# A new instruction order on four engines for the first two thirds of a fused decoder layer

**Profile.** One profiled execution on the slowest core, in us unless ns is written; L12 is line 12 of the kernel. 1 busy time (PEld: TensorE's weight loads), 2 busy tenths in 40 slices (PEclk: granted clock), 3 DMA queues, 4 the chain that ended last, 5 costly groups with the idle time before them and its releaser, 6 DMA issues.

```text
span 363.7 us, 5740 instructions
## 1 busy us (share of the span) xinstructions
PE 284.2 (78%) x1518; PEld 212.9 (59%) x1518; DVE 224.8 (62%) x488; ACT 230.7 (63%) x456; POOL 200.4 (55%) x381
## 2 busy tenths in 40 slices
PE   1277457575696797998998999498699999999950
PEld 1255225242474585776877677376488888888640
DVE  4699999999386669849856764433344444444420
ACT  3789877968366696877867766434455555555440
POOL 2465867758556257566746847534344444444542
PEclk9998759695599999999999999989999999999995
DMA  7999968762983621013002201201411111100000
GB/s 235 391 388 386 249 116 165 148 142 71 190 164 73 114 71 47 11 47 118 0 31 87 61 29 60 87 29 58 117 44 49 54 58 35 55 31 24 29 8 0
DMA packets 17406, 37.02 MB, mean 102 GB/s; under 512 B 1503, under 2 KB 1631, under 8 KB 17376
## 3 DMA queue, kind: packets, MB, share of 16 engines
q0 software_dynamic: 6496, 15.74, 18.6%
q1 hardware_dynamic: 10880, 20.92, 17.2%
HBM read 26.68 MB, written 10.76 MB: 103 GB/s over the span
## 4 chain that ended last, share of the span: by engine, by line
PE 36%; issue 8%; POOL 6%; ACT 6%; DVE 5%; DMA 5%; POOLq 0%; DVEq 0%; ACTq 0%; SPq 0%
PE bank_m L1316 4%; PE bank_m L1320 4%; PE bank_m L1317 4%; PE bank_z L1316 3%; PE bank_z L1317 3%; PE bank_z L1320 3%; DMA sorted_rows<-r,place 3%; PE bank_y L1316 3%; PE bank_y L1317 3%; PE bank_y L1320 3%; PE bank_tr L1285 2%; DMA rows<-sorted_rows 2%; PE bank_q L1285 2%; POOL n_d L313 2%; POOL x L353 1%
## 5 line engine op out<-in xcount | busy, mean ns | idle before, releaser
L312 POOL TENSOR_SCALAR n_v<-n_dev 128x1 f32<-128x1 f32 (+1 forms) x46 | 9.8, 214 | 66.1 <-ACT x L642 28.1
L1316 PE MATMUL bank_y<-c_hi,h_hi 128*128 x76 | 31.6, 416 | 3.5 <-issue 1.8
L1316 PE MATMUL bank_z<-c_hi,a_hi 128*128 x76 | 32.6, 429 | 2.2 <-ACT a_hi L610 2.0
L1316 PE MATMUL bank_m<-f_hi,m_hi 128*128 128x512 f32 x76 | 31.8, 419 | 1.7 <-ACT m_hi L610 1.7
L930 DVE TENSOR_TENSOR act_z<-bank_z,act_z 128x512 f32<-128x512 f32 x19 | 13.1, 691 | 32.2 <-ACT act_z L624 31.9
L1317 PE MATMUL bank_z<-c_lo,a_hi 128*128 x76 | 31.5, 414 | 0.0
L358 POOL DMA_INDIRECT out<-r,token_of x19 | 20.7, 1088 | 19.5 <-ACT r L649 16.4
L1317 PE MATMUL bank_y<-c_lo,h_hi 128*128 x76 | 30.1, 396 | 0.0
L1317 PE MATMUL bank_m<-f_lo,m_hi 128*128 128x512 f32 x76 | 30.1, 396 | 0.0
L313 POOL TENSOR_TENSOR n_d<-n_v,minus_half 128x1 f32<-128x1 f32 (+1 forms) x46 | 27.7, 603 | 3.8
L353 POOL TENSOR_TENSOR x<-x,bias_b 128x512 f32<-128x512 f32 x19 | 24.6, 1296 | 6.8 <-PE bank_q L1285 6.4
(11 more groups left out here) (205 smaller groups left out, 856.4 us busy)
## 6 DMA issues: line engine op xcount, KB each, us to landing
f_sum<-in_factors POOLq DMA_DIRECT2D x7, 1024.0 KB, 9.4
rows<-sorted_rows SPq DMA_DIRECT2D x19, 256.5 KB, 2.8
xs<-in_x SPq DMA_DIRECT2D x8, 512.0 KB, 6.5
c_stage<-in_ctx_t SPq DMA_DIRECT2D x4, 1024.0 KB, 14.3
sorted_rows<-pad_row SPq DMA_DIRECT2D x1, 1539.0 KB, 20.5
w_stage<-in_wf_t SPq DMA_DIRECT2D x1, 1024.0 KB, 8.9
w_stage<-in_wi_t SPq DMA_DIRECT2D x1, 1024.0 KB, 11.1
w_stage<-in_wg_t SPq DMA_DIRECT2D x1, 1024.0 KB, 13.2
```

Source lines behind the costliest of these rows:

```text
L1316: t.matmul(bank[:], hi[:, c, :], w_hi(c), start=(c == 0), stop=False)
```

**Old kernel.**

| what | value |
|---|---|
| median of three runs | 368.54 us (367.43 to 371.08) |
| the profiled execution | 365.52 us, span 363.7 us |
| TensorE matmul busy | 284.2 us, 78% |
| ScalarE busy | 230.7 us, 63% |
| VectorE busy | 224.8 us, 62% |
| GpSimd busy | 200.4 us, 55% |
| granted TensorE clock, mean | 0.928 of full |

**Task.**

```python
x = layernorm(x + attn(x))              # x: 4 x 512 x 512
x = layernorm(x + experts(x, tok, ctx)) # ctx: 4 x 512 x 512
x = layernorm(x + ffn(x))
# attn: q(.) = ternary weights, 8-bit activations
i = q(x, Wi); f = sigmoid(q(x, Wf)); i = silu(i) * (1 - f)
h = scan over tokens: h = f * h + i
return q(rmsnorm(q(x, Wg)) * g_w * h * sigmoid(h), Wo)
# experts: one of four per token, chosen by its id; Wg = Wu = Wd = ctx[e]
y = (silu(x @ c.T) * (x @ c.T)) @ c.T
# ffn
einsum('btd,rde->bte', x, factors) / sqrt(8) + bias   # 8 factors of 512 x 512
```

**Change tried.** Every engine's list is permuted from its first step to the last group's piece; the tail is left as it is. No step is added or taken away, and tile shapes, buffers, banks, the order of SyncE's loads and the conditions inside each step stay. Turns 1 to 4 are now written out singly. Group 4's projections stand around the first `transpose_a` and `up`, and slots 1 and 2 enter in that stretch as well. The sixteen subtractions of `low_of_ctx`, before in runs of 6, 6 and 4, and the sixteen copies of `high_of_ctx`, before in runs of 4, are placed one to three at a time between other steps. Turns 5 to 7 keep a loop with another order, and the piece for the last group too. A few waits that stood between steps are written as constants.

TensorE, before and after, at the seam:

```diff
-                for turn in range(1, MERGE + 1):
...
-                    project_back(p)
-
+                silu_h_by_token(3)
+                project_f(4)
                 transpose_a(0)
+                project_i(4)
                 up(0)
-
-                for turn in range(MERGE + 1, N_GROUPS):
+                project_g(4)
+                transpose_h(0)
+                pe.wait_ge(s.oqt, 3)
+                transpose_x(5)
+                spread_max(5)
+                pe.wait_ge(s.o, GT * MERGE)
+                down(0)
+                transpose_a(1)
...
+                for turn in range(MERGE + 2, N_GROUPS):
```

VectorE at the same place:

```diff
-                    low_of_ctx(range(6 * turn - 6, min(6 * turn, N_EXPERTS * KC)))
-                    residual_1(p)
-
+                low_of_ctx([12])
+                residual_1(2)
+                output(3, 0)
+                low_of_ctx(range(13, 15))
+                output(3, 1)
+                rescale_f(4, 0)
+                max_x(5, 0)
+                low_of_ctx([15])
+                rescale_f(4, 1)
                 low_a(0)
-
-                for turn in range(MERGE + 1, N_GROUPS):
+                rescale_i(4, 0)
+                max_x(5, 1)
+                max_o(3, 0)
```

GpSimd in the loop of one group and two slots:

```diff
                     token_of_row(n + 1)
+                    store(n - 3)
                     power_1(p)
-                    if n >= 2:
-                        store(n - 2)
-                    add_bias(n - 1)
                     power_2(n)
                     scatter_rows(p)
-                    if is_group(g + 2):
-                        power_x(g + 2)
+                    store(n - 2)
```

TensorE in the piece for the last group:

```diff
-                after(pe, s.tml, n - 2)
+                pe.wait_ge(s.tml, n - 2)
                 transpose_o(p)
+                up(n)
+                project_back(p)
+                transpose_h(n)
                 pe.wait_ge(s.oqt, p + 1)
                 transpose_m(n - 2)
-                up(n)
-                project_back(p)
+                down(n)
+                transpose_a(n + 1)
+                transpose_m(n - 1)
                 mix(n - 2)
-                transpose_h(n)
-                transpose_a(n + 1)
-                down(n)
-                transpose_m(n - 1)
                 up(n + 1)
```

More of the change, by code:

```diff
@@ L446, in _ @@
[L446 to L449, removed]
-                for turn in range(MERGE + 1, N_GROUPS):
-                    g, p, n = turn, turn - 1, 2 * turn - LEAD
+                scale_o(0)
+                weight_ready(W_O)
+                scale_g(1)
+                power_x(3)
+                number_rows(0)
+                power_1(0)
+                add_factor(2)
+                pool.wait_ge(s.padded, 16)
@@ new lines, in _ @@
+                scatter_rows(0)
+                scale_o(1)
+                add_factor(3)
+                scale_g(2)
+                power_x(4)
+                number_rows(1)
+                power_1(1)
+                add_factor(4)
+                scale_o(2)
+                scatter_rows(1)
+                scale_g(3)
+                power_x(5)
+                add_factor(5)
+                number_rows(2)
+                power_1(2)
+                scatter_rows(2)
+                token_of_row(0)
@@ new lines, in _ @@
+                scale_o(3)
+                quantise_o(3)
+                add_factor(6)
+                power_2(0)
+                token_of_row(1)
+                add_bias(0)
+                scale_g(4)
+                power_x(6)
+                number_rows(3)
+                add_factor(7)
+                power_1(3)
+                token_of_row(2)
+                power_2(1)
+                scatter_rows(3)
+                for turn in range(MERGE + 2, N_GROUPS):
+                    g, p, n = turn, turn - 1, 2 * turn - LEAD
+                    number_rows(p)
@@ L653, in _ @@
                 a.activation(warm[:], ones[:, 0:1], ACT.Silu).then_inc(s.warm, 1)
-                for g in range(2):
-                    square_x(g, 0)
-                    square_x(g, 1)
+                square_x(0, 0)
+                square_x(0, 1)
+                square_x(1, 0)
+                square_x(1, 1)
                 weight_sum(W_F)
+                weight_sum(W_I)
                 x_by_channel(0)
                 max_row(0)
-                weight_sum(W_I)
                 weight_ready(W_F)
@@ L662, in _ @@
                 weight_sum(W_G)
+                weight_sum(W_O)
                 weight_ready(W_I)
                 tanh_f(0, 0)
+                forget(0, 0)
+                weight_ready(W_G)
+                silu_i(0, 0)
+                square_x(2, 0)
+                square_g(0, 0)
+                x_by_channel(1)
                 tanh_f(0, 1)
[L666 to L669, removed]
                 silu_i(0, 1)
+                high_of_ctx(0, range(0, 1))
@@ L671, in _ @@
+                max_row(1)
                 forget(0, 1)
-                square_g(0, 0)
+                silu_h(0, 0)
+                square_x(2, 1)
                 square_g(0, 1)
[L674 to L678, removed]
-                silu_h(0, 1)
[L680 to L709, removed]
@@ L711, in _ @@
-                square_1(MERGE - 1)
-                high_a(0)
-                norm_1(MERGE - 1)
-                for turn in range(MERGE + 1, N_GROUPS):
+                silu_h(0, 1)
+                square_o(0, 0)
+                square_o(0, 1)
+                tanh_f(1, 0)
+                high_of_ctx(0, range(1, 4))
+                tanh_f(1, 1)
+                square_g(1, 0)
+                silu_i(1, 0)
+                forget(1, 0)
+                forget(1, 1)
+                x_by_channel(2)
@@ new lines, in _ @@
+                high_of_ctx(1, range(0, 1))
+                weight_ready(W_O)
+                silu_i(1, 1)
+                o_by_channel(0)
+                square_g(1, 1)
+                max_row(2)
+                silu_h(1, 0)
+                high_of_ctx(1, range(1, 3))
+                square_x(3, 0)
+                square_x(3, 1)
+                square_1(0)
+                high_of_ctx(1, range(3, 4))
+                silu_h(1, 1)
+                square_x(4, 0)
+                norm_1(0)
@@ new lines, in _ @@
+                square_o(1, 0)
+                square_g(2, 0)
+                square_o(1, 1)
+                square_g(2, 1)
+                tanh_f(2, 0)
+                high_of_ctx(2, range(0, 2))
+                tanh_f(2, 1)
+                x_by_channel(3)
+                silu_i(2, 0)
+                forget(2, 0)
+                silu_i(2, 1)
+                forget(2, 1)
+                o_by_channel(1)
+                high_of_ctx(2, range(2, 3))
+                max_row(3)
+                square_x(4, 1)
@@ new lines, in _ @@
+                high_of_ctx(2, range(3, 4))
+                high_of_ctx(3, range(0, 1))
+                silu_h(2, 0)
+                silu_h(2, 1)
+                square_x(5, 0)
+                high_of_ctx(3, range(1, 2))
+                square_1(1)
+                square_o(2, 0)
+                square_o(2, 1)
+                tanh_f(3, 0)
+                norm_1(1)
+                silu_i(3, 0)
+                high_of_ctx(3, range(2, 3))
+                silu_i(3, 1)
+                tanh_f(3, 1)
@@ new lines, in _ @@
+                forget(3, 0)
+                forget(3, 1)
+                square_x(5, 1)
+                square_g(3, 0)
+                x_by_channel(4)
+                o_by_channel(2)
+                square_g(3, 1)
+                silu_h(3, 0)
+                max_row(4)
+                silu_h(3, 1)
+                square_1(2)
+                high_of_ctx(3, range(3, 4))
+                square_o(3, 0)
+                high_a(0)
+                norm_1(2)
+                square_x(6, 0)
@@ new lines, in _ @@
+                square_x(6, 1)
+                silu_i(4, 0)
+                silu_z(0)
+                tanh_f(4, 0)
+                square_o(3, 1)
+                square_g(4, 0)
+                high_h(0)
+                square_g(4, 1)
+                x_by_channel(5)
+                silu_i(4, 1)
+                tanh_f(4, 1)
+                high_a(1)
+                square_2(0)
+                o_by_channel(3)
+                norm_2(0)
+                silu_z(1)
+                max_row(5)
@@ L716, in _ @@
+                forget(4, 0)
+                high_h(1)
+                forget(4, 1)
+                high_m(0)
+                high_a(2)
+                square_1(3)
+                silu_h(4, 0)
+                silu_h(4, 1)
+                square_2(1)
+                norm_1(3)
+                norm_2(1)
+                for turn in range(MERGE + 2, N_GROUPS):
                     g, p, n = turn, turn - 1, 2 * turn - LEAD
                     silu_z(n - 1)
+                    square_o(p, 0)
+                    high_h(n - 1)
+                    tanh_f(g, 0)
+                    square_g(g, 0)
+                    square_o(p, 1)
```

(205 more changed lines are left out.)

234 lines of the change are left out of this document (77 added, 157 removed).

**Estimate beforehand.** VectorE was taken to set the pace while only attention groups run, TensorE from about 105 us. Idle stretches of 6.7 + 7.2 + 4.1 + 4.8 = 22.8 us, about half won (12 us), gave 356.5 us, range 350 to 364 us.

**After the run.** Change in run time: -7.4%.

In the comparison the changed kernel took 341.99 us (median of four, 341.6 to 343.8) against 369.8 us; the ratio is 0.9264, with an interval of 0.9199 to 0.933. Timed again beside the experiments, the kernel before had a median of 369.04 us (19 runs), which makes the gain 27 to 28 us. The traced executions are 340.3 and 363.7 us long, 23.4 us apart: the traced one of before is a little shorter than its timed ones.

The account below looks back on a forecast made before the run.

Parts of the forecast that it names:

- While only attention groups run, VectorE is full: Between 50 and 75 us VectorE is busy 24.47 of 25 us, so no order of its list can shorten that stretch.
- The seam: Where the first slot follows attention-only work: VectorE idles 2.07 and 4.63 us, to be filled by groups 3 and 4, 6.7 us.
- TensorE's idle 7.2 and 4.1 us: TensorE's idle time to win: 7.2 us from 105 to 145 us, then 2.0 and 2.1 us in the two following stretches.
- little is left: GpSimd scattering a group before storing a slot brings rows earlier, but with TensorE 94 to 95% busy gains little.
- The last piece: Last group's piece: TensorE waits 1.26 and 3.52 us, 4.8 us together; the second moves behind a product not needing it.
- the sum: Idle time to win over all stages: 6.7 + 7.2 + 4.1 + 4.8 = 22.8 us.
- I expect about half: Of the 22.8 us of idle time, about half, 12 us, was expected to be won.
- the three reasons for the cut: Idle time overlaps on both engines, the first `up` comes behind some 3 us more VectorE steps, some waits only move.
- the overlap at the seam: Idle time where the first slot begins overlaps on both engines, so it can't all be won; no separate size given.
- The strongest way to the other side: First `up` slips, rows return later, TensorE runs the first merged turn at half clock: some 8 us lost, about 371 us.

**Why the prediction was wrong.**

The prediction was 356.5 us, in a range of 350 to 364 us; the kernel takes 342.0 us. The direction was right, the size was not.

- **The main cause.** TensorE sets the pace from the first slot on, and the new lists took away most of its idle time. From the end of the first slot's first product to that of the first tail slot it was idle for 21.8 us before and is for 5.7 us now; its busy time there fell by 8.3 us more, half of it since group 4's work was done earlier, the rest, by the traces, at waits that are gone and at a clock that no longer falls behind them. (Below, up(n) is the first product of slot n.) With only the front new (all up to the first turn with two slots) the kernel takes 364.0 us; with the loop of turns 5 to 7 new as well, 350.3 us; with the last group's piece too, 342.0 us. Added in this order, the front is worth 5.0 us of the 369.0 us, the loop 13.8 us and the piece 8.3 us. Which moves in the loop make its share is only partly shown: one of them is GpSimd's order, below.

- **While only attention groups run, VectorE is full, so nothing is won there.** This held, as far as the runs tell. The first product ends at 100.8 us before and 100.2 us after. With the sixteen subtractions and copies back in runs the kernel takes 344.1 us, at most some 2 us more.

- **The seam: 6.7 us of VectorE's idle time, won by group 4's work ahead of the first product.** The size was near (up(2) ends 8.3 us earlier) and the reason incomplete. With just that work moved in the old kernel the time stayed at 367.6 us against 369.0, since TensorE then waited 5.27 us for the next slots' rows. The traces show what else the change did: group 2 is scattered 2.4 us earlier than in the kernel before (97.56 against 99.93 us), and the next 1 MB of factors is issued behind the loads of rows and not ahead of them. Neither of the two was tried alone.

- **TensorE's idle 7.2 and 4.1 us from 105 to 225 us, of which "little is left" for GpSimd's order to win where TensorE is 94 to 95% busy.** The second half of this failed. Turns 5 to 7 (from up(2) to up(8)) got shorter by 8.0 us, of 93.5: 5.6 us of idle time and 2.4 us of busy time for the same work. GpSimd's order is a strong lever: with the slot's store back ahead of the group's scatter the changed kernel takes 349.9 us, 7.9 us more. The store waits for ScalarE's last step of the turn, and the scatter behind it goes 3.4 us late.

- **The last piece: 4.8 us in two waits, the longer one ended by a product moved ahead of it.** The mechanism was right and the size short. That one move in the old piece brings 3.7 us (350.3 to 346.6 us), of which some 1.4 us are the clock: after the wait of 3.52 us TensorE's granted clock was 0.70 for the next 4.8 us, which the sum left out. The piece and the first tail slot behind it gained 8.7 us, because four more waits of 0.8 to 1.5 us (for low parts, high parts and the hidden product) weren't in the sum either.

- **"I expect about half", 12 of 22.8 us.** This is the step that put the time outside the range. As much as the whole sum was won: 25.0 us in the traces up to the first tail slot, 23.4 us in all, 27 to 28 us by the medians. That it came so near is in part luck, as only 16.1 us of it are idle time of TensorE and 8.3 us are busy time. By stage, the seam and what follows won 11.2 us up to up(3) (149.0 us before), where the sum had 13.9 us up to 145 us; the rest of turns 5 to 7 won 5.1 us for 4.1; the piece and the first tail slot 8.7 us for 4.8. So of the three reasons for the cut, the overlap at the seam took some 3 us at most. The first product did start 1.1 us later, behind VectorE's longer list, but its matmuls took 0.39 us at full clock in place of 0.63, and it ended 0.6 us earlier; that gain in clock was not foreseen. And few waits moved elsewhere. They did move where the lists were changed in one stage or on one engine. With only the front new, a lead of 6.1 us at up(2) is 2.7 us at up(3) and 1.3 us at up(11). TensorE waits 3.63 us in turn 5, since ScalarE's old list copies the factors early and their last load lands at 127.7 us. That wait is not the whole reason: with these copies later in the list the time was 363.9 us, no different within its spread.

- **The strongest way to the other side, a late first product and half clock in the first merged turn.** It did not come in the changed kernel. From 100.2 us on the granted clock is 1.00 in each stretch up to the end of the last piece. The mechanism is real, though. With only group 4's first work moved in the old kernel, the wait of 5.27 us is followed by a granted clock of 0.70 from 114 to 121 us. With only the front new it is 0.93 in turn 5, and four matmuls take 1.91 us in place of 1.09. The Trainium skill (TensorE: Matmul & The Clock Gate, "Part 1: The HAM clock gate") gives two levels, 1.2 and 2.4 GHz; the two durations differ by 1.75 times, nearly that.

**What to carry to other kernels.**

When a change reorders the lists of all engines together, sum the idle time of the engine at its limit, stage by stage, and don't halve the sum without a reason that has a size: here as much came (22.8 us summed, 25.0 us won). When it reorders one engine or one stage, the next in-order list can give the gain back, as it did here with the front alone. Price a long wait with the slower clock behind it. On an engine that issues DMAs, look at each step that waits for another engine's last result: whatever stands behind it waits too, and the order of two neighbours was worth 7.9 us of 342 here. The Trainium skill (Perfetto Trace Analysis, "Optimization Strategy") says that interleaving stretches with different limiting engines may help. The runs agree, with most of the gain only once the lists behind the interleaved part are fitted too (5.0 us with the front alone, 27 us with all of it).

**What the runs showed of the hardware.**

- TensorE's busy time isn't constant for the same work. The first matmul of a product shows 0.48 or 0.49 us behind transposes, with a wait or without, against 0.39 to 0.40 us within it and where it follows another product directly; four transposes show 0.66 us after a wait and 0.60 us without one.
- Some waits cost more than their length, since TensorE goes on at half clock. Behind a wait of 3.52 us a matmul took 0.63 us in place of 0.39: the granted clock was 0.70 over 4.8 us in the kernel before, and 0.68 over 5.4 us with the old last piece behind the new loop. Behind the wait of 5.27 us it was 0.70 over 7 us.
- A load of 1 MB that accumulates into the factors took 9.01 us from issue to landing, and seven of them follow one another, the last landing at 127.7 us in the kernel with only the front new: a floor there for whatever needs their sum.
- Two loads of 256.5 KB were in place within 3.2 us of their issue when the 1 MB accumulating load ahead of them had been issued 13.6 us before, and 7.3 to 7.4 us after it when it had been issued 3.3 to 3.4 us ahead of them. The issue of an indirect DMA keeps GpSimd for about 1.07 us.
